# Rotary embedding in a local attention stage: who adds the two rotated terms, VectorE or GpSimd

### What is the reference?

```python
def _apply_rope(x, sin, cos):
    x1, x2 = (x[..., ::2], x[..., 1::2])
    out = jnp.stack([x1 * cos - x2 * sin, x1 * sin + x2 * cos], axis=-1)
    return out.reshape(x.shape)
...
h = _rmsnorm(x, attn_norm_w)
qkv = h @ qkv_w + qkv_b
...
q = _apply_rope(q, sin, cos)
k = _apply_rope(k, sin, cos)
...
logits = jnp.einsum('bhqd,bhkd->bhqk', q, k) / math.sqrt(DH)
mask = (j > i) | (i - j > WINDOW)
logits = jnp.where(mask, -jnp.inf, logits)
lse = jax.nn.logsumexp(logits, axis=-1, keepdims=True)
denom_log = jnp.logaddexp(lse, attn_sink.reshape(1, H, 1, 1))
attn = jnp.exp(logits - denom_log)
y = jnp.einsum('bhqk,bhkd->bhqd', attn, v)
```

### What was edited?

The limit `NDVE` goes from 3 to 24. VectorE then makes the sum of each block in its own queue, right behind the two terms, and GpSimd's 21 sums are gone; those that wait for the sum wait for VectorE's semaphore `d_ts0` in place of GpSimd's `d_ts`. GpSimd waits for its own previous subtraction before that of a key block.

```diff
-        NDVE = 3
+        NDVE = 3 * NG
@@ GpSimd, for each block r
                 else:
                     if n >= 2:
                         pool.wait_ge(d_s, 8 * (n - 1))
+                    if r:
+                        pool.wait_ge(d_lo, r)
                     for q in range(2):
                         rows_ = slice(q * DH, (q + 1) * DH)
                         ins = pool.tensor_tensor(KL[q][rows_, n % 2], TS[rows_, r % 2],
```

### What does the profiler show before the change?

How to read it: one execution, slowest core, us unless ns; L and a number is a source line. 1 busy time by engine, 2 the same in 40 slices (tenths; PEclk the granted TensorE clock), 3 DMA queues, 4 the chain that set the end, 5 groups by cost and what they waited for, 6 DMA issues and landing times.

```text
span 484.9 us, 8263 instructions
## 1 busy us (share of the span) xinstructions
PE 351.2 (72%) x2683; PEld 306.0 (63%) x2683; DVE 295.9 (61%) x966; ACT 212.2 (44%) x593; POOL 209.9 (43%) x216
## 2 busy tenths in 40 slices
PE   2850598178989737898988989798885896799200
PEld 2840598047988626798988988787784564466100
DVE  4552121359858599779887898789933662135522
ACT  2220265043444214767776777657553443244200
POOL 4025777460000354636455363634472075174372
PEclk9965699669989876799998999899995999799755
DMA  4871365550050021323537232111535032633321
GB/s 114 329 235 34 95 190 188 189 212 2 0 148 1 0 60 45 77 59 78 153 78 222 64 75 73 45 44 42 178 109 205 23 114 77 231 94 99 102 60 32
DMA packets 30434, 50.62 MB, mean 104 GB/s; under 512 B 6756, under 2 KB 19423, under 8 KB 30313
## 3 DMA queue, kind: packets, MB, share of 16 engines
q1 hardware_dynamic: 25972, 40.29, 27.6%
q0 software_dynamic: 3888, 9.59, 6.6%
q10 hardware_dynamic: 533, 0.22, 0.2%
HBM read 33.81 MB, written 13.55 MB: 98 GB/s over the span
## 4 chain that ended last, share of the span: by engine, by line
PE 41%; DVE 18%; issue 15%; POOL 14%; DMA 8%; ACT 2%; POOLq 1%; SPq 0%; DVEq 0%
PE top L1150 5%; PE mid L1283 5%; POOL xs_dram L835 5%; PE bank L1036 3%; PE mid L1123 2%; DVE BIG L1802 2%; PE mid L1124 2%; PE top L1303 2%; DVE BIG L1798 2%; PE bank L1137 2%; PE bank L1259 2%; PE mid L960 1%; POOL W2L L844 1%; PE top L1191 1%; PE bank L890 1%
## 5 line engine op out<-in xcount | busy, mean ns | idle before, releaser
L1150 PE MATMUL top<-BIG,PTC 128*128 128x64 f32 x448 | 60.6, 277 | 9.4 <-ACT PTC L1474 7.5
L1150 PEld LDWEIGHTS top<-BIG,PTC 128*128 128x128 f32 x448 | 57.3, 198 | 12.7 <-ACT PTC L1474 12.1
L835 POOL DMA_INDIRECT xs_dram<-XR,slot x32 | 32.8, 1026 | 36.1 <-DVE slot L1912 20.0
L800 POOL TENSOR_TENSOR BIG<-BIG 128x512 f32<-128x512 f32 x21 | 26.8, 1274 | 42.3 <-DVE BIG L1802 37.0
L1490 ACT ACTIVATE YT<-YT,nm 128x128 f32<-128x128 f32 (+1 forms) x64 | 28.6, 449 | 20.3 <-DVE nm L1950 20.2
L1283 PE MATMUL mid<-BIG,VBD 128*64 (+1 forms) x256 | 34.5, 414 | 3.9 <-ACT VBD L1518 3.2
L1490 ACT ACTIVATE XNS<-XNS,nm 128x256 f32<-128x256 f32 x64 | 32.1, 506 | 11.2 <-DVE nm L1950 11.2
L693 POOL TENSOR_SCALAR ve<-mv 128x4 f32<-128x4 f32 x8 | 1.8, 230 | 78.7 <-DVE mv L1562 78.6
L1124 PE MATMUL mid<-HL,HH 128*128 128x256 f32 (+1 forms) x128 | 35.4, 297 | 0.0
L812 POOL TENSOR_TENSOR HL<-BIG,W2L 64x512 fp32r<-64x512 f32 x16 | 22.9, 1431 | 24.7 <-ACT W2L L1442 24.2
L1945 DVE CUSTOM_DVE_ANT_0 XNS<-mid,own_head 128x256 f32<-128x256 f32 x64 | 24.5, 419 | 10.2 <-PE mid L1124 10.1
(11 more groups left out here) (343 smaller groups left out, 1029.2 us busy)
## 6 DMA issues: line engine op xcount, KB each, us to landing
ys_dram<-W SPq DMA_DIRECT2D x16, 256.0 KB, 2.6
BIG<-in_L_ffn_packed_dram SPq DMA_DIRECT2D x5, 578.0 KB, 9.1
VTH<-HH SPq DMA_DIRECT2D x16, 128.0 KB, 2.3
VTH<-W2H SPq DMA_DIRECT2D x16, 128.0 KB, 2.4
VTL<-HH SPq DMA_DIRECT2D x16, 128.0 KB, 2.3
VTL<-W2H SPq DMA_DIRECT2D x16, 128.0 KB, 2.3
BIG<-in_L_ffn_packed_dram SPq DMA_DIRECT2D x5, 384.0 KB, 4.2
BIG<-in_L_ffn_packed_dram SPq DMA_DIRECT2D x1, 1728.0 KB, 7.5
```

The source lines that it names most:

```text
L800: pool.tensor_tensor(TS[:, r % 2], T1[:, r % 2], T2[:, r % 2], ALU.add).then_inc(d_ts, 1)
L835: pool.indirect_dma_start(xs1_dram[b], bass.IndirectOffsetOnAxis(ap=slot1[:, u, k:k + 1], axis=0), XR[:, u, :], None, bounds_check=SLOTS1 ...
L1150: mm = pe.matmul(o, PT[:, q % 2, (2 * hd + kb) * P:(2 * hd + kb + 1) * P], VS[:, b * TPB + i - 1 + kb, g * DH:(g + 1) * DH], start=(kb == ...
```

### What were the times without the change?

| what | value |
|---|---|
| median of 3 runs (lowest to highest) | 482.64 us (482.63 to 491.12) |
| profiled execution: its time, its span | 486.69 us, 484.9 us |
| granted TensorE clock, mean | 0.866 |
| busy over the span: PE, DVE, ACT, POOL | 351.2, 295.9, 212.2, 209.9 us |
| busy in 270 to 290 us: PE, DVE, ACT, POOL | 18.97, 18.00, 14.84, 10.03 of 20 us |
| busy in 210 to 230 us: PE, DVE, ACT, POOL | 18.01, 17.44, 14.56, 10.26 of 20 us |
| chain that ended last, pieces in 260 to 300 us with GpSimd's sum | one, at 285.96 us, 1.28 us long |

### Did it help?

The kernel now needs 1.8% more time.

The kernel with the change takes 494.59 us (median of 4 runs, 489.71 to 497.58) beside 485.71 us for the kernel before (482.63 to 491.12). The ratio is 1.0175, with a 95% interval of 1.0109 to 1.0241: the change is slower clear of the noise, and whether by more than 2% stays unclear. The forecast was 484.6 us with a range of 479.5 to 490. Both kernels have a faster and a slower state, the ratio is taken over the faster runs alone, and as the profiled execution (497.58 us, granted clock 0.851) is a slower one, its rows are used only where a second profile of the same kernel, at 495.41 us, shows the same.

What follows compares the result with a forecast made beforehand. VectorE's queue was taken to pace a nearly full TensorE. Sums and waits added 15.1 us, 9.2 us came back, and a third of the remaining 5.9 us passed through: +2 us, 484.6 us, range 479.5 to 490.

Steps and rivals of the forecast that it cites:

- 21 sums at 0.69 us: On VectorE, the sums taken over from GpSimd add 14.5 us, together 15.1 us with 0.03 us each for waits.
- what GpSimd's sums had cost VectorE: At the small instruction behind VectorE's maximum, each GpSimd sum costs about 0.44 us; 21 times, 9.2 us is given back.
- Its strongest rival: Behind the block, subtractions cause the delay; nothing given back, 15.1 us land in full: 497.7 us; slower by over 2%: 0.09.
- A third of what is left comes through: Of 5.9 us net on VectorE over 21 blocks, idle time in most groups lets a third reach the end: +2 us.
- GpSimd's shorter work: GpSimd's sum is seldom on the chain ending last (one 1.28 us piece in 40 us); shorter rotation saves at most that.

### Why was the prediction wrong?

**Main cause.** The change makes the kernel slower (494.59 us against 485.71, ratio 1.0175) because the sums that it puts on VectorE meet GpSimd's subtraction of the key block, which the change leaves where it was. A group rotates a block of queries, the block of keys and a second block of queries; while VectorE makes the sum of this third block, GpSimd is at the subtraction for the keys. Of the seven third blocks whose sum was moved, six had it last 1.64 to 1.65 us instead of 0.69, five of them ending 0.54 or 0.55 us after the key subtraction (2.95 us for both halves) had ended and one as long after its first half, and the step in which it stands took 5.05 us instead of 3.69 (0.44 us of that come back in the next step).

With the key subtraction cut from 512 to 64 columns, which leaves out a part of the computation, no sum was held, and the kernels with and without the change took 482.40 and 482.52 us: the change cost nothing any more. With all work kept and the subtraction moved behind the sum, two groups of eight steps, in which TensorE's granted clock was 0.99 to 1.00 in all three kernels, took 20.2 us each, against 19.9 and 20.1 in the kernel before and 21.4 and 21.3 with the change. That kernel's time, 492.56 us, is not told apart from the 495.10 us of the change beside it: the hold moved on to the instructions of the maximum, and two later steps, in which VectorE waits for roots that GpSimd makes behind that subtraction, took 11.0 us instead of 8.0. So the times show that the loss hangs on the key subtraction, and the traces that it does so by the hold.

**The step that failed: 21 sums at 0.69 us.** The forecast priced each sum that VectorE takes over at the median of the three that it made before, though their longest was 1636 ns and stood in the same row. That one began at 174.55 us, under a key subtraction that ran from 172.70 to 175.64; the forecast had the collision before it, at a third of the cases, and read past it. The sums measured 0.96 us on average in the attention steps, 20.2 us for 21, against 14.5 budgeted: 5.7 us more, all of it in one step of a group, where it stands ahead of a maximum that ScalarE and TensorE wait for. Not all of the 10 us by which the time was missed belong to this step: the forecast stood on a median of 482.64 us for the kernel before, and one run more moved that to 485.71.

**Right in total, in part by luck: what GpSimd's sums had cost VectorE.** The forecast took the long small instruction behind the maximum (0.60 us instead of 0.16) as VectorE held by GpSimd's sum, and gave back 0.44 us for each of 21 sums, 9.2 us. The instruction fell from 22.6 to 13.5 us in all, by 9.1 us. The mechanism was read rightly: in the kernel before it was long beside one of GpSimd's sums 13 times, and each time it ended 0.01 to 0.03 us after that sum. But those 13 make 7.2 us and not 21 times 0.44; the other 2 us were holds by other GpSimd instructions, the key subtraction among them, that no longer fell on it. The Trainium skill, "SBUF — State Buffer", section "Who interferes with whom", states that a VectorE instruction with two SBUF inputs contends with a GpSimd instruction that reads SBUF, and that one with at most one SBUF input, outside the 2-port performance modes, does not. The trace agrees: under the key subtraction the first term, which reads PSUM and one SBUF tile beside its column of biases, kept 0.74 us, the second term, with two tiles in SBUF, went from 0.74 to 1.24. The moved sum, with two tiles in SBUF like that second term, was exposed in the same way to what GpSimd still ran; the forecast used the hold for the relief and not for the added work. Its strongest rival, 497.7 us with nothing given back, lies nearer to the measured time, but by luck: 9.1 us were given back.

**A third of what is left comes through: not a fraction, but a matter of place.** Of the work that the change adds to VectorE's queue, less what it gives back, the forecast let a third pass to the end. Where no sum was held, 7 us net passed to the end as nothing at all (482.40 against 482.52 us); with the six held sums, 20.3 - 9.1 = 11.2 us net came out as 6.8 to 8.9 us by the medians of two measurements. Taking each rotated block's step with the step behind it, and the shortest of five groups, the first block took 4.67 us against 4.71 before, the second 5.82 against 5.72, the third 5.96 against 5.04. The forecast also had GpSimd's shorter work save next to nothing; in two steps late in the attention, where VectorE waits for GpSimd's roots, the change took 8.0 us against 9.6, so it gained 1.6 us there.

**What stays open.** The time does not split as the held third sums alone would have it. With the third sums alone on VectorE the kernel lost 2.3 us by the medians, with the other fourteen alone 2.9 us, though in its trace five whole groups took 107.7 us, as before (107.8), and with the third sums alone 112.5. Part of the loss goes with TensorE's granted clock: over 31 runs of the kernel before, 0.01 less mean clock goes with 2.9 us more time. Seven runs of the change had 0.862 against 0.872, 2.9 us by that line, and lay another 4.6 us above it. The kernel with the third sums alone lay 1.8 us above it, the one with the other fourteen 0.9 us. Whether the change lowers the clock by the gaps it makes in TensorE's work, or the chip granted less for other reasons, was not settled. That the two go together is seen in the traces: over the five whole groups the granted clock was 0.90 and 0.92 in the two of the change and 0.91 with the third sums alone, where sums were held, and 0.96 or 0.97 in those of the five other kernels, where none was. But the lower clock is not the whole loss, since in the two groups at 0.99 to 1.00 the change still took 1.2 to 1.5 us more. One gap in the change's second profile, by stretches (columns: length; busy time of PE, PEld, DVE, ACT, POOL with counts; granted clock; DMA share; GB/s):

```profile
262.00:266.00 4.00, 4.00 (x35) 3.82 (x35) 3.45 (x7) 1.94 (x7) 1.27 (x1) 1.00 0.62 136
266.00:270.00 4.00, 2.20 (x21) 2.09 (x20) 3.93 (x16) 2.96 (x11) 1.57 (x2) 1.00 0.96 336
270.00:274.00 4.00, 4.00 (x23) 4.00 (x23) 3.33 (x10) 2.28 (x7) 1.33 (x1) 0.56 0.56 203
274.00:278.00 4.00, 4.00 (x24) 4.00 (x24) 2.22 (x10) 2.17 (x7) 2.23 (x2) 0.59 0.53 122
```

TensorE was busy for 2.20 of 4 us, and in the next 8 us its clock was mostly at the lower of its two levels (1.2 GHz; 0.5 is half speed), where it did 23 and 24 matmuls in 4 us instead of 35. This gap lies ahead of the held sum, which began at 270.23 us, and the kernel before has one at the same place (2.30 of 4 us from 260 us, then 0.50 from 264 to 266 and 0.98 from 266 on). So the gap is not the change's own; the lower clock lasted longer behind it, but one trace of each does not say how much of that is.

### What carries over to other kernels?

Before work is moved from GpSimd to VectorE, look up what GpSimd still runs at the moment the moved instruction will start: here the sum, with two inputs in SBUF, ended only after the GpSimd instruction beside it, so its price was its own time plus most of that remainder (0.69 us became 1.65). Read the maximum of a row beside its median: here the one long instance out of three was the case that the change brought six times more. And ask where the added time stands: 7 us in steps with room cost nothing, while the one step with none added about 0.9 us a group in the traces.

### What was not expected of the hardware?

The hold also fell on tiny instructions: one of 128 x 2 elements, 0.16 us undisturbed, lasted up to 0.90 us in the kernel before. All 28 of them that took over 0.2 us there ended 0.01 to 0.03 us after an instruction of GpSimd. A GpSimd subtraction over 64 partitions took as long as one over 128: 1.28 us in the median of the key halves, 1.27 us for the query block, so splitting the key block by partitions doubles the time in which it can hold VectorE.
